# Two residual rows, x1's inverse ahead of the mask, shared weights split in quarters, expert chunks subtracted in four pieces

**Profiler page.** How to read it: one execution, slowest core, us unless ns; L and a number is a source line. 1 busy time by engine, 2 the same in 40 slices (tenths; PEclk the granted TensorE clock), 3 DMA queues, 4 the chain that set the end, 5 groups by cost and what they waited for, 6 DMA issues and landing times.

```text
span 837.0 us, 20966 instructions
## 1 busy us (share of the span) xinstructions
PE 779.0 (93%) x6510; PEld 635.8 (76%) x6510; DVE 597.3 (71%) x1482; ACT 476.4 (57%) x1023; POOL 406.7 (49%) x583
## 2 busy tenths in 40 slices
PE   7899998999999998999979999999999999999981
PEld 6666666666666677888868888888888888888870
DVE  5688888788888877766547676666676667766665
ACT  5567676676757463554425655565555655555534
POOL 6546566665665303788714444444444444443305
PEclk9899999999999999999989999999999999999997
DMA  4544321212210113775513333333333323333365
GB/s 127 183 186 177 121 78 56 61 51 68 75 40 20 53 48 103 230 222 191 173 64 72 62 53 52 53 62 53 51 52 57 58 44 60 53 51 52 70 208 201
DMA packets 54870, 77.25 MB, mean 92 GB/s; under 512 B 6784, under 2 KB 47872, under 8 KB 53632
## 3 DMA queue, kind: packets, MB, share of 16 engines
q1 hardware_dynamic: 35296, 45.37, 17.0%
q0 software_dynamic: 13296, 17.87, 12.7%
q10 hardware_dynamic: 6192, 12.85, 5.3%
HBM read 39.41 MB, written 36.66 MB: 91 GB/s over the span
## 4 chain that ended last, share of the span: by engine, by line
PE 40%; POOL 24%; issue 18%; DMA 7%; DVE 5%; ACT 4%; POOLq 0%; ACTq 0%; SPq 0%; DVEq 0%
PE psum L796 19%; PE psum L890 11%; POOL slot_rows L577 9%; DMA in_sb<-slot_rows 4%; PE psum L871 3%; POOL q_pair L506 3%; POOL prod L535 2%; POOL k_affine L497 2%; PE psum L781 2%; POOL xT_lo L490 2%; POOL xb_sb L519 2%; POOL sum_rows L614 2%; PE psum L648 1%; POOL k_affine L499 1%; DVE f_stats L1700 1%
## 5 line engine op out<-in xcount | busy, mean ns | idle before, releaser
L1604 DVE TENSOR_TENSOR down_lo<-down_sb,down_hi 128x1024 fp32r<-128x1024 f32 x71 | 87.0, 1226 | 85.3 <-ACT down_hi L1184 85.3
L890 PE MATMUL psum<-down_hi,hT_hi 128*128 128x256 f32 x412 | 125.6, 305 | 3.0 <-DVE hT_lo L1403 3.0
L614 POOL DMA_INDIRECT sum_rows<-y_sb,back_index x71 | 111.8, 1574 | 23.0 <-issue 23.0
L1184 ACT ACTIVATE down_hi<-down_sb 128x1024 fp32r x71 | 75.2, 1059 | 75.1 <-PE psum L890 75.1
L890 PE MATMUL psum<-down_hi,hT_lo 128*128 128x256 f32 x412 | 115.5, 280 | 0.0
L890 PE MATMUL psum<-down_lo,hT_hi 128*128 128x256 f32 x412 | 115.3, 280 | 0.0
L570 POOL TENSOR_TENSOR turn<-ones 128x1 f32<-128x1 f32 x71 | 22.9, 323 | 182.0 <-ACT y_sb L1194 167.3
L1050 ACT ACTIVATE in_hi<-psum 128x256 fp32r<-128x256 f32 x103 | 39.6, 384 | 110.9 <-PE psum L781 110.9
L1410 DVE TENSOR_TENSOR h_sb<-psum,h_sb 128x512 f32<-128x512 f32 x103 | 71.1, 691 | 24.3 <-PE psum L796 16.4
L796 PE MATMUL psum<-up_all,in_hi 128*128 x284 | 88.0, 391 | 0.0
L1403 DVE TENSOR_TENSOR hT_lo<-psum,hT_hi 128x512 fp32r<-128x512 f32 x103 | 70.7, 686 | 21.5 <-ACT hT_hi L1173 21.4
(11 more groups left out here) (214 smaller groups left out, 2035.9 us busy)
## 6 DMA issues: line engine op xcount, KB each, us to landing
slot_rows<-zero_rows SPq DMA_DIRECT2D x8, 1174.5 KB, 5.5
in_sb<-slot_rows SPq DMA_DIRECT2D x71, 130.5 KB, 2.6
xT_sb<-xT SPq DMA_DIRECT2D x32, 128.0 KB, 3.6
x_sb<-x SPq DMA_DIRECT2D x32, 128.0 KB, 2.3
down_sb<-ffn_w SPq DMA_DIRECT2D x8, 512.0 KB, 4.1
gate_raw<-ffn_w ACTq DMA_DIRECT2D x8, 512.0 KB, 4.2
up_raw<-ffn_w ACTq DMA_DIRECT2D x8, 512.0 KB, 4.1
own_sb<-sum_rows SPq DMA_DIRECT2D x16, 256.0 KB, 5.6
```

Of the source, the lines that this page charges most:

```text
L614: pool.indirect_dma_start(out=sum_rows, in_=y_sb[:, b, :], in_offset=None, out_offset=bass.IndirectOffsetOnAxis(ap=back_index[:, m % 4:m % ...
L890: mm = pe.matmul(y_ps(i, t.parity == 0), h_part[:, m, :], w[:, m * C:(m + 1) * C], start=m == 0 and n == 0, stop=m == inner - 1 and n == l ...
L1184: act.activation(down_hi[:, :], words_of_expert, ACT.Copy).then_inc(part_hi_done, 1)
L1604: dve.tensor_tensor(down_lo[:, :], words_of_expert, down_hi[:, :].bitcast(F32), ALU.subtract).then_inc(part_lo_done, 1)
```

**Starting point.**

| what | before |
|---|---|
| median of 3 runs | 835.18 us (833.53 to 835.19) |
| profiled execution, its time | 838.73 us |
| profiled execution, its span | 837.0 us |
| PE busy | 779.0 us (93%) |
| DVE busy | 597.3 us (71%) |
| ACT busy | 476.4 us (57%) |
| POOL busy | 406.7 us (49%) |
| mean granted clock of PE | 0.978 |

**Task.**

```python
q, k, v = split(x @ Wqkv + bqkv)
kerq, kerk = square(gamma * normalised(q or k) + beta)       # over all 256 channels
out = (kerq . cumsum(kerk v)) / (kerq . cumsum(kerk) + 1e-6)  # per head, causal
x = layernorm(x + out @ Wo + bo)                              # this is x1
shared = (silu(x @ sg.T) * (x @ su.T)) @ sd.T
p = sigmoid(x @ router.T + bias); top 2, weights p / sum
routed = sum_e w_e * ((silu(x @ wg_e.T) * (x @ wu_e.T)) @ wd_e.T)
x = layernorm(x + shared + routed)
```

**Patch.**

`res` gets two rows, used by turns, so that VectorE's residual of tile i waits for the x1 and the logits of tile i-2 in place of tile i-1. VectorE takes x1's inverse and shift ahead of the first mask of a step, where they stood behind the second mask. The shared gate, up and down weights are split in quarters of 256 columns over four steps each (ScalarE's from steps 9, 13 and 23, GpSimd's one step later), where each was split in one piece (ScalarE at the end of steps 11, 13 and 23, GpSimd in steps 12, 14 and 24); ScalarE's quarter stands between the high part of x and the key rows. The low part of an expert chunk is subtracted by VectorE in four pieces of 256 columns.

```diff
-            res = at("res", [C + E])
+            res = at("res", [2, C + E])
-        split_step = (12, 14, 24)
+        split_step = (10, 14, 24)
+        QUARTERS = CHUNK // C
 # GpSimd
-            def split_shared_lo(which):
+            def split_shared_lo(which, q):
+                part = slice(q * C, (q + 1) * C)
+                pool.wait_ge(quarter_done, which * QUARTERS + q + 1)
                 if which < 2:
-                    pool.wait_ge(hi_done, which + 1)
-                    pool.tensor_tensor(shared_lo[:, which, :], shared_raw[:, which, :], shared_hi[:, which, :].bitcast(F32),
-                                       ALU.subtract).then_inc(lo_done, 1)
+                    lo = pool.tensor_tensor(shared_lo[:, which, part], shared_raw[:, which, part],
+                                            shared_hi[:, which, part].bitcast(F32), ALU.subtract)
+                    if q == QUARTERS - 1:
+                        lo.then_inc(lo_done, 1)
 ...
                 for which in range(3):
-                    if now.index == split_step[which]:
-                        split_shared_lo(which)
+                    if 0 <= now.index - split_step[which] < QUARTERS:
+                        split_shared_lo(which, now.index - split_step[which])
 # ScalarE
-                act.activation(logits[:, i, :], res[:, C:], ACT.Copy, scale=ln_inv[:, :]).then_inc(logit_done, 1)
+                act.activation(logits[:, i, :], res[:, t.parity, C:], ACT.Copy, scale=ln_inv[:, :]).then_inc(logit_done, 1)
 ...
                 if third:
                     split_x_hi(third)
+                for which in range(3):
+                    if 0 <= now.index - split_step[which] + 1 < QUARTERS:
+                        split_shared_hi(which, now.index - split_step[which] + 1)
                 if second:
                     key_rows(after)
 ...
                 if last:
                     x1_std(last)
-                for which in range(3):
-                    if now.index == split_step[which] - 1:
-                        split_shared_hi(which)
 # VectorE
             def split_lo(j):
                 which, e = CHUNKS[j]
-                dve.wait_ge(hi_done, j + 3)
-                dve.tensor_tensor(expert_words(which, LOW, e), raw_words(which, e), expert_words(which, HIGH, e).bitcast(F32),
-                                  ALU.subtract).then_inc(lo_done, 1)
+                dve.wait_ge(hi_done, j + 1)
+                for q in range(QUARTERS):
+                    part = slice(q * C, (q + 1) * C)
+                    lo = dve.tensor_tensor(expert_words(which, LOW, e)[:, part], raw_words(which, e)[:, part],
+                                           expert_words(which, HIGH, e).bitcast(F32)[:, part], ALU.subtract)
+                lo.then_inc(lo_done, 1)
 ...
-                wait(dve, x1_done, i)
-                wait(dve, logit_done, i)
-                dve.tensor_tensor(res[:, :], wo_ps, xb_sb[:, b, :], ALU.add).then_inc(res_done, 1)
+                wait(dve, x1_done, i - 1)
+                wait(dve, logit_done, i - 1)
+                dve.tensor_tensor(res[:, b, :], wo_ps, xb_sb[:, b, :], ALU.add).then_inc(res_done, 1)
 ...
                     add_state(last, 1)
+                if before_last:
+                    x1_inverse(before_last)
+                    x1_shift(before_last)
                 mask(now, 0)
                 if last:
                     attn_out(last)
                 mask(now, 1)
                 if second:
                     qk_stats(second)
-                if before_last:
-                    x1_inverse(before_last)
-                if second:
                     qk_moments(second)
-                if before_last:
-                    x1_shift(before_last)
                 if last:
                     residual(last)
```

More of the change, by code:

```diff
@@ L262, in x1_row @@
             return x1_all[:, t.index - SIDE, :]
-        names = """down_hi_done down_lo_done hT_lo_done w_hi_done w_lo_done x_hi_done x_lo_done consts_set masks_set tables_set wqkv_loaded bqkv_loaded params_loaded gu_loaded zero_set zero_filled down_loaded hi_done lo_done
+        names = """down_lo_done hT_lo_done w_hi_done w_lo_done x_hi_done x_lo_done consts_set masks_set tables_set wqkv_loaded bqkv_loaded params_loaded gu_loaded zero_set zero_filled down_loaded hi_done lo_done quarter_done
             bank_set half_hi_done bias_put bv_spread bv_mm bv_eps_set bo_ready qk_mm v_mm v_copied stats_done aggr_done std_done std_eps_done inv_std_done shift_done norm_done
@@ L272, in post_ln_block @@
         s = {n: sem(n) for n in names.split()}
-        (down_hi_done, down_lo_done, hT_lo_done, w_hi_done, w_lo_done, x_hi_done, x_lo_done, consts_set,
+        (down_lo_done, hT_lo_done, w_hi_done, w_lo_done, x_hi_done, x_lo_done, consts_set,
          masks_set, tables_set, wqkv_loaded, bqkv_loaded, params_loaded, gu_loaded, zero_set, zero_filled,
-         down_loaded, hi_done, lo_done, bank_set, half_hi_done, bias_put, bv_spread, bv_mm, bv_eps_set,
+         down_loaded, hi_done, lo_done, quarter_done, bank_set, half_hi_done, bias_put, bv_spread, bv_mm, bv_eps_set,
          bo_ready, qk_mm, v_mm, v_copied, stats_done, aggr_done, std_done, std_eps_done, inv_std_done,
@@ L519, in residual_input @@
                 pool.tensor_tensor(xb_sb[:, b, 0:C], x_sb[:, b, :], bo_sb[:, 0:C], ALU.add).then_inc(xb_done, 1)
-            def split_shared_lo(which):
+            def split_shared_lo(which, q):
+                part = slice(q * C, (q + 1) * C)
+                pool.wait_ge(quarter_done, which * QUARTERS + q + 1)
                 if which < 2:
-                    pool.wait_ge(hi_done, which + 1)
-                    pool.tensor_tensor(shared_lo[:, which, :], shared_raw[:, which, :], shared_hi[:, which, :].bitcast(F32),
-                                       ALU.subtract).then_inc(lo_done, 1)
-                else:
-                    pool.wait_ge(down_hi_done, 1)
-                    pool.tensor_tensor(down_lo[:, :], down_raw[:, :], down_hi[:, :].bitcast(F32),
-                                       ALU.subtract).then_inc(down_lo_done, 1)
+                    lo = pool.tensor_tensor(shared_lo[:, which, part], shared_raw[:, which, part],
+                                            shared_hi[:, which, part].bitcast(F32), ALU.subtract)
+                    if q == QUARTERS - 1:
+                        lo.then_inc(lo_done, 1)
+                else:
+                    lo = pool.tensor_tensor(down_lo[:, part], down_raw[:, part], down_hi[:, part].bitcast(F32),
+                                            ALU.subtract)
+                    if q == QUARTERS - 1:
+                        lo.then_inc(down_lo_done, 1)
             def products(t):
@@ L1029, in make_x1 @@
                 act.wait_ge(ln_shift_done, i + 1)
-                act.activation(x1_row(t)[:, 0:C], res[:, 0:C], ACT.Identity, scale=ln_inv[:, :],
+                act.activation(x1_row(t)[:, 0:C], res[:, t.parity, 0:C], ACT.Identity, scale=ln_inv[:, :],
                                bias=ln_shift[:, i:i + 1]).then_inc(x1_done, 1)
@@ L1057, in silu, with split_shared_hi @@
                 act.activation(h_sb[:, :], src, ACT.Silu).then_inc(silu_done, 1)
-            def split_shared_hi(which):
+            def split_shared_hi(which, q):
+                part = slice(q * C, (q + 1) * C)
                 if which < 2:
                     act.wait_ge(gu_loaded, 16)
-                    act.activation(shared_hi[:, which, :], shared_raw[:, which, :], ACT.Copy).then_inc(hi_done, 1)
+                    act.activation(shared_hi[:, which, part], shared_raw[:, which, part], ACT.Copy).then_inc(quarter_done, 1)
                 else:
                     act.wait_ge(down_loaded, 16 * (E + 1))
-                    act.activation(down_hi[:, :], down_raw[:, :], ACT.Copy).then_inc(down_hi_done, 1)
+                    act.activation(down_hi[:, part], down_raw[:, part], ACT.Copy).then_inc(quarter_done, 1)
             def split_x_hi(t):
@@ L1377, in x1_stats @@
                 wait(dve, ln_aggr_done, i)
-                dve.bn_stats(ln_stats[:, :], res[:, 0:C]).then_inc(ln_stats_done, 1)
+                dve.bn_stats(ln_stats[:, :], res[:, t.parity, 0:C]).then_inc(ln_stats_done, 1)
             def x1_moments(t):
```

**Predicted.** It took TensorE as nearly full in the attention steps, with only its waits to win, behind a VectorE and ScalarE loop: 835.2 - 9 - 3 + 2, about 825, put at 826 us for a partly passed-on shift; range 819 to 833.5.

**After the run.** The changed kernel takes 809.14 us (median of 4 runs, 806.23 to 813.17), the kernel before 834.87 us (4 runs, 833.53 to 835.19). Its profiled execution took 813.17 us, with a span of 810.9 us; like that of the kernel before (838.73 us, span 837.0 us) it was about 4 us slower than the median.

What follows compares the result with a forecast made beforehand.

Steps and rivals of the forecast that it cites:

- the right loop: Attention steps: VectorE takes x1's inverse after both masks, ScalarE stands 41.9 us at the logits, VectorE waits 23.8 us for x1.
- 10 us for the attention steps: Attention steps: 9 us of TensorE's waits won, 3 us more at single-piece weight splits, less 2 us for the quarters.
- The inverse ahead and two rows remove both waits, and features, shift and inverses come forward.: Attention steps: ScalarE's 41.9 us and VectorE's 23.8 us waits go; features, shift and inverses come about 1 us forward each step.
- TensorE is nearly full, waits 0.2 to 0.3 us a step, and 9 of the 18.5 us of its waits are won.: Attention steps of about 8.35 us: of waits for spread inverses (7.4), features (5.6) and q_pair weight loads (5.5), 9 us won.
- The quarters give 3 us and cost 2.: Shared weights' splits: three single-piece places give 3 us; twelve steps with more ScalarE and GpSimd work take back 2 us.
- Four subtractions cost a little more than one, but VectorE idles there, so nothing is counted.: Expert chunks: four subtractions cost little more than one of 1.2 us; VectorE idles 15.9 us before hidden products; 0 us counted.
- The quarters make twelve steps 0.7 us longer, 841 us.: Attention steps: quarters ahead of key rows and k_affine lengthen twelve steps by 0.7 us, waits stay, 841 us; chance of slower 0.09.

**Why the prediction was right in its direction and wrong in its size.**

The prediction was 826 us with a range of 819 to 833.5; measured were 809.1 us. It saw the right loop, mis-sized what TensorE could win from it, and gave nothing for the part of the change that wins outside the attention steps. It counted 10 us for the attention steps, where the traces have 18.2 us, and nothing for the place where the shared expert's tiles end and the routed tiles begin (the seam), where they have 7.1 us.

**The main cause** of the 25.7 us is VectorE's order, in which the tiny inverse stood behind two masks of 1.22 us each. With x1's inverse and shift moved ahead of the first mask and nothing else changed, the kernel took 813.08 us against 833.93 (ratio 0.9745, 0.9696 to 0.9794; 21 us). ScalarE had stood 41.9 us in all at the logits for that inverse, and x1, the key features, q and k's standard deviation and the query features stand behind the logits in its order. TensorE's step fell from 8.36 to 7.6 us, and steps of both lengths were granted the full clock. The second cause is the subtraction in pieces: with it alone the kernel took 829.57 us against 833.93 (ratio 0.9937, 0.9913 to 0.9960; 4 to 5 us). The product of the two ratios is 0.968, the whole change measured 0.970.

**"The inverse ahead and two rows remove both waits, and features, shift and inverses come forward."** Right as to the waits: ScalarE's for the inverse fell from 41.9 to 0.2 us, and VectorE's 23.8 us for the one residual row went. But the two parts do not share the credit. Two rows alone took 834.15 us, ratio 1.001 (0.998 to 1.004). VectorE's wait of 0.86 us a step at the residual moved to one of 1.04 us for ScalarE's standard deviation, which stood behind the same late x1. With the inverse early, x1 is written 1.25 us before the residual starts, so one row is nearly enough. The kernel with inverse, two rows and pieces took 807.40 us, ratio 0.9689, where the inverse alone and the pieces alone, both with one row, multiply to 0.968. The wait for the buffer was a symptom of the late inverse.

**"TensorE is nearly full, waits 0.2 to 0.3 us a step, and 9 of the 18.5 us of its waits are won."** This is the step that failed most: the 9 us were the mis-sized term. The attention steps ended 18.2 us earlier in the changed kernel, in spite of a new wait of 5.07 us, and 21.8 us earlier with the inverse alone. Two errors lay in it. The idle time printed before a matmul was taken for what TensorE loses: 0.21 us before the turned inverses, where the distance from the start of the matmul ahead of them was 0.49 us and became 0.13 us without the wait, so 0.36 us was to be won. A matmul's modelled end covers the first part of a wait behind it. With the shorter way to the scores, 0.48 to 0.26 us, and the scores themselves, 1.18 to 1.07 us, such a step lost 0.69 us. The weight loads came nearer, from the other side: 0.42 us before the same turned inverses, and 13.3 us in all, where the matmuls' rows have 7.4 us and the distances from start to start, each less 0.13 us, add up to 11.1 us over the same 24 waits. Perfetto Trace Analysis in the Trainium skill, section "Identifying the Most-Contended Engine", says that matmul busy time is a poor measure of how close TensorE is to its limit, as matmuls are pipelined, and names the achieved share of peak FLOPs and the busy share of weight loads in its place. The trace agrees: in the 50 us from 150 us on, with matmuls 47.64 us busy before and 50.00 after, weight loads rose from 33.76 to 37.40 us, 11%, while a step shrank by 9%. The second error was to halve the 18.5 us for waits "hidden behind matmuls"; with the inverse alone more was won than the whole sum. And it was not won at every place counted: 5.6 us of the sum were TensorE's waits for the key features ahead of the scores, of which 2.8 us stayed with the inverse alone and which were 7.6 us in the changed kernel.

**"The quarters give 3 us and cost 2."** Near in the sum, wrong in the ground. As the change places them they give no difference that the runs show: with single pieces put back the kernel took 807.40 us, ratio 0.9689 against 0.9698. In the trace the quarters removed slow steps of 9.2 us, but ScalarE's first down quarter stands early in step 23, before the load has landed, and made a step of 12.43 us. With these quarters two steps later the attention steps ended at 268.2 us, against 275.1 as placed and 270.8 with single pieces, and the kernel took 805.32 us, ratio 0.9635 (0.9572 to 0.9698), which overlaps the changed kernel's. So in the traces, one execution each, the place cost 6.9 us of the attention steps, and the spreading is worth some 2.6 us, which is little more than the 2.2 us by which traces with the same steps differ. The prediction had costed ScalarE's and GpSimd's time and had not asked whether the data had arrived.

**"Four subtractions cost a little more than one, but VectorE idles there, so nothing is counted."** Right for VectorE, which took 1.42 us where it took 1.22 us and lost nothing by it; wrong for the kernel. GpSimd was the engine to ask about. Its 64 sends, the indirect DMAs that bring the routed tiles' rows to their slots, took 94 us. Sixteen of them met one of the sixteen one-piece subtractions, and eleven of these took 1.9 us where 0.97 is usual. TensorE waited 4.3 us at the seam for the rows and then ran matmuls at the lower granted clock: the stretch from 400 to 450 us was granted 0.93 of full speed before and 1.00 after. With four pieces the sends took 82 us and the step over the seam 5.08 us, 7.1 us less. The page had shown GpSimd's sends as 9% of the chain that ended last, and the prediction did not use it.

**"The quarters make twelve steps 0.7 us longer, 841 us."** The other side did not come about; the steps with quarters took 7.4 to 7.6 us wherever neither they nor the one or two steps ahead waited for a load. GpSimd had the room: it still stood 49.4 us in all waiting for the key features.

What stays open: the two rows beside the early inverse were not run as a pair by themselves; that they win nothing rests on the two ratios above and on the kernel with the inverse alone, where VectorE waited for x1 only four times (5.7 us). The clock's share of the 7.1 us at the seam was not measured apart from the wait's.

**What to carry to other kernels.**

For TensorE take the distance from start to start over a place where it waits, and compare it with a place where it doesn't; the printed idle time before a matmul is only a part of the loss (0.21 of 0.36 us here). When an in-order engine waits for a tiny operation that another engine has put behind long ones, move the tiny one forward before adding a buffer: the buffer's wait may be the same wait further on. When an engine with idle time gets a different instruction length, ask what its neighbour is doing in that moment, and when an operation is moved to an earlier place, look up when its load lands.

**What the runs showed of the hardware.**

A GpSimd instruction that issues an indirect DMA and meets a VectorE subtraction of two SBUF tensors is held up by about what is left of that subtraction. In the kernel before, a send took 1.93 us with 1.09 us left, 1.68 with 0.84 and 1.35 with 0.50, against 0.97 us alone. At most it took 1.97 us with pieces of 1.22 us, 1.42 us with pieces of 0.64 us and 1.21 us with pieces of about 0.35 us (the stretches of 1.28 and 1.42 us by their pieces). SBUF — State Buffer in the Trainium skill, section "Who interferes with whom", says that a VectorE instruction with two SBUF inputs contends with a GpSimd instruction that reads SBUF, and that the second to come is blocked until the first is done. The sends take their row numbers from SBUF, and the traces agree where the subtraction came first. Where the send came first (332.74 us, the subtraction at 333.31 us, in the kernel before) neither took longer, 0.98 and 1.22 us. The same section says of an earlier probe that such a two-input operation did not stall DMAs of GpSimd; here it did, by up to 1.00 us a time (1.97 against 0.97 us), and the measurement decides.
